# Keys of two tiles from one pass over the matrix blocks, turned as they are made, and the odd tile's projection from rounded parts

## The edit

The keys' product is turned round: a 128x128 block of M is the stationary, and the moving rows are the turned contexts of two tiles side by side, 256 columns. The result is `kwT` for both tiles at once, without a transpose, and ScalarE adds the bias as it evicts. An even iteration makes the first four blocks of key columns for both tiles of a pair (evicted to `kw_first`, moved to `kwT` later by a DMA), an odd one the last four. Both parts of M now come from DRAM, in sixteen units of the same size; the setup also stores the rounded part there. Both contexts of a pair are turned in the even iteration: that of the odd tile in the places in the loop over s where keys were turned, that of the even tile where contexts were turned before. The odd tile's projection is made of three products of rounded parts in place of one float32 product; its context is split on ScalarE (s = 4) and VectorE (s = 5). The iterations are unrolled in pairs.

```diff
+        UNITS = 16
+        m_ring = sb("m_ring", [P, SLOTS, 2, 2, P], F32R)
+        cT_hi = sb("cT_hi", [P, T, 2, P], F32R)
+        cT_lo = sb("cT_lo", [P, T, 2, P], F32R)
+        kwT = sb("kwT", [P, T, 2, P])
+        kw_first = sb("kw_first", [P, TS, 2, P])
+        c_odd = sb("c_odd", [P, D])
+        m_units = nc.dram_tensor("m_units", [2, TS, TS, P, 2, 2, P], F32, kind="Internal").ap()
...
+                            g = f_order[i // 2]
                             sp.wait_ge(copied, evicted_by_dve(n + 1))
-                            sp.dma_start(m_low[(i % 2) * T + f_order[i // 2]],
-                                         m_stage[:, i % STAGES, :].bitcast(F32)).then_inc(m_stored[i % STAGES], 16)
+                            sp.wait_ge(m_hi_made, i + 1)
+                            sp.dma_start(m_units[i % 2, :, g // 2, :, 0, g % 2, :].rearrange("f p c -> p f c"),
+                                         m_hi[:, g, columns(i)].rearrange("p (f c) -> p f c", f=TS).bitcast(F32)
+                                         ).then_inc(m_stored[i % STAGES], 16)
+                            sp.dma_start(m_units[i % 2, :, g // 2, :, 1, g % 2, :].rearrange("f p c -> p f c"),
+                                         m_stage[:, i % STAGES, :].rearrange("p (f c) -> p f c", f=TS).bitcast(F32)
+                                         ).then_inc(m_stored[i % STAGES], 16)
...
-        cT_hi = sb("cT_hi", [P, T, P], F32R)
-        cT_lo = sb("cT_lo", [P, T, P], F32R)
+        wqk_hi = sb("wqk_hi", [P, P], F32R)
+        wqk_lo = sb("wqk_lo", [P, P], F32R)
+        c_odd_hi = sb("c_odd_hi", [P, D], F32R)
+        c_odd_lo = sb("c_odd_lo", [P, D], F32R)
...
+        def of_pair(buf, j, h):
+            return buf[:, 4 * h:4 * h + 4, j, :]
+        def bank4(bank):
+            return bank[:, :].rearrange("p (t c) -> p t c", t=4)
+        def turned_contexts(k, n):
+            return 2 * k + n
...
-            for k in range(3):
-                body(k, True, k >= 1, k >= 2)
-            with engine.Fori(3, NB) as k:
-                body(k, True, True, True)
-            body(NB, False, True, True)
-            body(NB + 1, False, False, True)
+            for k in range(4):
+                body(k, k % 2, True, k >= 1, k >= 2)
+            with engine.Fori(4, NB - 1, 2) as k:
+                body(k, 0, True, True, True)
+                body(k + 1, 1, True, True, True)
+            body(NB, 0, False, True, True)
+            body(NB + 1, 1, False, False, True)
...
-                def low_unit(u):
-                    sp.dma_start(m_ring[:, u % SLOTS, :].bitcast(F32), m_low[u]).then_inc(m_loaded[u % SLOTS], 16)
-                def body(k, prepare, attend, chain):
+                def key_unit(part, u):
+                    sp.dma_start(m_ring[:, u % SLOTS, :, :, :].rearrange("p e g c -> p (e g c)").bitcast(F32),
+                                 m_units[part, u // TS, u % TS].rearrange("p e g c -> p (e g c)")
+                                 ).then_inc(m_loaded[u % SLOTS], 16)
+                def body(k, odd, prepare, attend, chain):
...
+                        sp.wait_ge(qk_done, nth(2, b - 1, 2))
+                        sp.dma_start(c_odd[:, :], ctx_[b + 1]).then_inc(c_odd_loaded, 16)
...
+                            key_unit(odd, u)
                     if prepare and attend:
                         sp.wait_ge(ffn_done, nth(2, c, 2))
-                        sp.wait_ge(cT_done, nth(2, b - 1, 2))
-                        sp.dma_start(c_in[:, :], ctx_[b]).then_inc(c_loaded, 16)
+                        if not odd:
+                            sp.dma_start(c_in[:, :], ctx_[b]).then_inc(c_loaded, 16)
                         sp.wait_ge(v_done, nth(2, b - 1, 2))
                         sp.dma_start(xn[:, :], x[b]).then_inc(xn_loaded, 16)
-                    if attend:
-                        sp.wait_ge(kwT_done, nth(2, a, 2))
+                    if attend and odd:
+                        sp.wait_ge(kw_ready, nth(2, a, 2))
+                        sp.wait_ge(sc1_done, nth(1, c, 1))
+                        sp.dma_start(kwT[:, 0:TS, :, :].rearrange("p f j s -> p (f j s)"),
+                                     kw_first[:, :, :, :].rearrange("p f j s -> p (f j s)")).then_inc(kw_moved, 16)
+                    if attend:
+                        sp.wait_ge(biased, nth(1, c, 1))
+                        sp.wait_ge(normed[1], nth(1, c, 1))
                         sp.dma_start(x1[:, :], x[a]).then_inc(x1_loaded, 16)
...
+                def turned_keys(a, odd, h):
+                    act.wait_ge(kw_unit_done, nth(16, a, 8 * h + 8))
+                    if odd:
+                        act.wait_ge(sc1_done, nth(1, a - 2, 1))
+                    else:
+                        act.wait_ge(kw_moved, nth(8, a, 0))
+                    for f in range(2 * h, 2 * h + 2):
+                        to = kwT[:, TS + f, :, :] if odd else kw_first[:, f, :, :]
+                        last = nc.scalar.activation(to.rearrange("p j s -> p (j s)"), acc[:, f * 2 * P:(f + 1) * 2 * P], ACT.Identity,
+                                                    bias=key_bias[:, TS * odd + f:TS * odd + f + 1])
+                    last.then_inc(kw_ready, 1)
+                def context_rounded(k, j, h, n):
+                    act.wait_ge(cT_done, turned_contexts(k, n))
+                    act.wait_ge(kw_unit_done, nth(16, k - 1, 16))
+                    nc.scalar.activation(of_pair(cT_hi, j, h), bank4(shared[h]), ACT.Identity).then_inc(cT_hi_ready, 1)
...
-                        act.wait_ge(kw_unit_done, nth(16, a, 8))
-                        act.wait_ge(biased, nth(1, a - 1, 1))
-                        nc.scalar.activation(kw[:, half(0)], acc[:, half(0)], ACT.Identity).then_inc(kw_ready, 1)
+                        turned_keys(a, 1 - odd, 0)
...
+                        if chain and prepare and not odd and s == 6:
+                            context_rounded(k, 1, 1, 1)
...
+                        if prepare and odd and s == 4:
+                            act.wait_ge(c_odd_loaded, nth(8, b, 8))
+                            act.wait_ge(qk_done, nth(2, b - 2, 2))
+                            nc.scalar.activation(c_odd_hi[:, :], c_odd[:, :], ACT.Identity).then_inc(c_odd_hi_ready, 2)
...
-                        if prepare and attend and s == 6:
+                        if prepare and attend and s == 6 and (odd or not chain):
                             normalize(0, b, xn, xn)
                         if chain and s == 6:
                             act.wait_ge(attnT_done, nth(1, c, 1))
                             act.wait_ge(att_done, nth(2, c - 1, 2))
                             nc.scalar.activation(attnT[:, :], shared[1][:, 0:P], ACT.Identity).then_inc(attnT_ready, 1)
+                        if chain and prepare and not odd and s == 6:
+                            context_rounded(k, 1, 0, 2)
+                            normalize(0, b, xn, xn)
...
-                def keys_turned(a, h):
-                    dve.wait_ge(sc1_done, nth(1, a - 1, 1))
-                    dve.wait_ge(kwT_done, nth(2, a, 2 - h))
-                    nc.vector.tensor_tensor(kwT[:, 4 * h:4 * h + 4, :], shared[h][:, :].rearrange("p (t c) -> p t c", t=4),
-                                            key_bias[:, 4 * h:4 * h + 4].unsqueeze(2).to_broadcast([P, 4, P]),
-                                            ALU.add).then_inc(kwT_ready, 1)
+                def context_remainder(k, j, h, n):
+                    dve.wait_ge(cT_hi_ready, turned_contexts(k, n))
+                    nc.vector.tensor_tensor(of_pair(cT_lo, j, h), bank4(shared[h]), of_pair(cT_hi, j, h).bitcast(F32),
+                                            ALU.subtract).then_inc(cT_lo_ready, 1)
...
-                        if attend and s in (4, 6):
-                            keys_turned(a, (6 - s) // 2)
+                        if chain and prepare and not odd and s in (5, 6):
+                            context_remainder(k, 1, 6 - s, s - 4)
+                        if prepare and odd and s == 5:
+                            dve.wait_ge(c_odd_hi_ready, nth(1, b, 1))
+                            dve.wait_ge(qk_done, nth(2, b - 2, 2))
+                            nc.vector.tensor_tensor(c_odd_lo[:, :], c_odd[:, :], c_odd_hi[:, :].bitcast(F32),
+                                                    ALU.subtract).then_inc(c_odd_lo_ready, 2)
...
-                            dve.wait_ge(cT_hi_ready, nth(2, b, h + 1))
-                            nc.vector.tensor_tensor(tile4(cT_lo, h), shared[h][:, :], tile4(cT_hi, h).bitcast(F32),
-                                                    ALU.subtract).then_inc(cT_lo_ready, 1)
+                    if prepare and not attend:
+                        context_remainder(k, 1, 1, 1)
+                        context_remainder(k, 1, 0, 2)
+                    if prepare and not odd:
+                        context_remainder(k, 0, 0, 3)
```

(128 more changed lines are left out.)

13 lines of the change are left out of this document (4 added, 9 removed).

## What the kernel has to compute

```python
def attention_1(x, init):            # DQK = 64, C = 128, T = 1024
    q = einsum('dc,bct->btd', Wq, init) + bq
    k = einsum('dc,bct->bdt', Wk, init) + bk[None, :, None]
    attention = softmax(einsum('btd,bds->bts', q, k), axis=-1)
    v = einsum('oc,bct->bto', Wv, x) + bv
    return einsum('bts,bsc->bct', attention, v)

def attention_2(text, features):
    Q = einsum('btx,dx->btd', text, Wq) + bq
    K = einsum('bpx,dx->bpd', features, Wk) + bk
    attn = softmax(einsum('btd,bpd->btp', Q, K) / sqrt(1024), axis=-1)
    return einsum('btp,bpd->btd', attn, features)

x = x + attention_1(_layernorm(x), ctx)
x = x + ffn_signs(_layernorm(x))      # weights' signs, scales routed over 8 experts
x = x + attention_2(_layernorm(x), ctx)
x = x + low_rank(_layernorm(x))       # 8 heads of rank 16
```

## The kernel as it stood

| | |
|---|---|
| time, median of 3 | 2148.87 us (2147.27 to 2150.97) |
| profiled execution | 2148.65 us, span 2146.7 us |
| TensorE busy | 2120.8 us (99%), 11479 products |
| TensorE weight loads busy | 1665.8 us (78%) |
| VectorE busy | 1852.8 us (86%) |
| ScalarE busy | 1161.2 us (54%) |
| GpSimd busy | 263.8 us (12%) |
| TensorE on the chain that ended last | 91% |
| DMA | 254.03 MB, 118 GB/s |
| granted TensorE clock | 0.997 |

### Its profile

The page is one execution under the profiler, slowest core; times in us unless marked ns, Lnnn a source line. Parts: engine busy times, 40 slices in busy tenths (PEclk is TensorE's granted clock), DMA queues, the critical chain, the costliest instruction groups (busy, mean ns, idle before and its releaser), DMA issues.

```text
span 2146.7 us, 35672 instructions
## 1 busy us (share of the span) xinstructions
PE 2120.8 (99%) x11479; PEld 1665.8 (78%) x11479; DVE 1852.8 (86%) x3097; ACT 1161.2 (54%) x1722; POOL 263.8 (12%) x306
## 2 busy tenths in 40 slices
PE   9989999999999999999999999999999999999998
PEld 7867777777777777787777778777777777777776
DVE  8268898988888998888898988889898888899884
ACT  4145555655555565555555655555566555555542
POOL 0011111111101110111111111111111110111010
PEclk9999999999999999999999999999999999999999
DMA  6344343233443323334332333434323344332320
GB/s 215 146 157 128 118 135 103 93 119 127 127 135 119 112 93 107 127 127 137 117 127 100 95 127 117 137 121 133 107 88 117 127 127 137 117 119 93 100 69 30
DMA packets 110874, 254.03 MB, mean 118 GB/s; under 512 B 12976, under 2 KB 14272, under 8 KB 110848
## 3 DMA queue, kind: packets, MB, share of 16 engines
q1 hardware_dynamic: 110848, 253.69, 36.5%
HBM read 215.89 MB, written 20.97 MB: 110 GB/s over the span
## 4 chain that ended last, share of the span: by engine, by line
PE 91%; DVE 1%; ACT 1%; issue 1%; DMA 0%; POOL 0%; DVEq 0%; POOLq 0%; ACTq 0%
PE acc L1239 17%; PE shared L1168 7%; PE scores L1188 6%; PE acc L1199 6%; PE shared L1213 6%; PE acc L1202 6%; PE acc L1200 6%; PE shared L1214 6%; PE scores L1228 5%; PE scores L1227 5%; PE shared L1428 3%; PE shared L1354 3%; PE scores L1174 3%; PE scores L1377 3%; PE scores L1384 1%; PE scores L1404 1%
## 5 line engine op out<-in xcount | busy, mean ns | idle before, releaser
L1033 DVE TENSOR_TENSOR p_lo<-prob,p_hi 128x1024 fp32r<-128x1024 f32 x256 | 312.5, 1221 | 103.7 <-ACT p_hi L805 85.9
L798 ACT ACTIVATE prob<-scores 128x1024 f32<-128x1024 f32 x256 | 260.6, 1018 | 236.6 <-PE scores L1228 185.4
L901 DVE TENSOR_REDUCE neg_max<-scores 128x1 f32<-128x1024 f32 x256 | 307.0, 1221 | 42.1 <-PE scores L1188 35.6
L704 POOL TENSOR_TENSOR rstd<-var_eps,minus_half 128x1 f32<-128x1 f32 x128 | 126.9, 992 | 1732.0 <-DVE var_eps L891 1732.0
L805 ACT ACTIVATE p_hi<-prob 128x1024 fp32r<-128x1024 f32 x256 | 271.2, 1059 | 42.8 <-PE acc L1239 38.6
L1199 PE MATMUL acc<-m_hi,cT_hi 128*128 128x512 f32 x512 | 217.5, 425 | 0.9 <-DVE x L935 0.9
L1213 PE MATMUL shared<-signT,y_hi 128*128 128x512 f32 x512 | 204.5, 399 | 2.2 <-ACT oscale L787 2.2
L1227 PE MATMUL scores<-q_hl,k_hh 128*128 128x512 f32 x512 | 201.4, 393 | 1.9 <-DVE q_m L1015 1.5
L1202 PE MATMUL acc<-m_ring,cT_hi 128*128 128x512 f32 x512 | 202.9, 396 | 0.0
L1200 PE MATMUL acc<-m_hi,cT_lo 128*128 128x512 f32 x512 | 202.4, 395 | 0.0
L1228 PE MATMUL scores<-q_m,k_l 128*128 128x512 f32 x512 | 202.2, 395 | 0.0
(11 more groups left out here) (241 smaller groups left out, 4211.6 us busy)
## 6 DMA issues: line engine op xcount, KB each, us to landing
m_ring<-m_low SPq DMA_DIRECT2D x512, 256.0 KB, 3.1
c_in<-in_ctx SPq DMA_DIRECT2D x32, 512.0 KB, 3.3
xn<-in_x SPq DMA_DIRECT2D x32, 512.0 KB, 4.1
x<-in_x SPq DMA_DIRECT2D x32, 512.0 KB, 3.2
c_val<-in_ctx SPq DMA_DIRECT2D x32, 512.0 KB, 3.6
out_x<-oscale SPq DMA_DIRECT2D x32, 512.0 KB, 3.0
q_m<-q_hl SPq DMA_DIRECT2D x32, 256.0 KB, 3.1
k_hh<-k_hh SPq DMA_DIRECT2D x32, 256.0 KB, 3.5
```

Of the source, the lines that this page charges most:

```text
L901: nc.vector.tensor_reduce(neg_max[:, t:t + 1], scores[t % 2][:, :], AX_X, ALU.max, negate=True).then_inc(row_max, 1)
L1033: nc.vector.tensor_tensor(p_lo[s % 2][:, :], prob[s % 2][:, :], p_hi[s % 2][:, :].bitcast(F32), ALU.subtract).then_inc(p_lo_ready, 1)
```

## On the chip

Run time went up by 1.1%.

The changed kernel takes 2172.17 us (2171.72 to 2172.5), 1.1% more than before: the ratio is 1.011, 95% interval 1.0093 to 1.0128. The profiled execution has a span of 2169.8 us, 23.1 us over the one before, at the same granted clock (0.998).

The account below looks back on a forecast made before the run. The prediction took TensorE to bound the kernel, 2120.8 of 2146.7 us busy. It summed 2149 + 7 (key products) - 5 (spared work) + 3 (even iterations) + 3 (start) = 2157 us, range 2125 to 2195.

Parts of the forecast that it names:

- The even iterations would lose 3 us in all to a rounding ahead of the last exponential: Even iterations: ScalarE rounds half a context ahead of the last exponential, delaying the copy of the denominators; plus 3 us.
- A key product of 256 columns costs 0.119 us against 0.233 for 512, which adds 7 us: Key products: 192 of 256 columns per pair replace 96 of 512, adding 0.46 us a pair, 7 us over 16 pairs.
- The fear of a fixed 0.02 us per product: Key products: main uncertainty, a fixed part in each product's time; at 0.02 us the kernel would take 2180 us or more.
- TensorE is spared 39 us, nearly all of which turns into waiting for the copy: Sixteen key transposes and a cheaper odd projection spare 2.4 us a pair; TensorE waits for VectorE's denominators' copy, gaining only 5 us.
- the 0.3 counted: Odd iteration's loop over key blocks: the gain in us a pair expected to reach the end, 5 us in all.
- If VectorE is not what binds there, the kernel takes 2113 us: Odd loop over key blocks: rival keeping all 39 us with free narrow products, 2113 us; no own chance, faster 0.28.
- The second context at the start adds 3 us: Start of the kernel: a second context is needed there, counted as plus 3 us.

## Afterwards

### Why the kernel became slower, and where the forecast of plus 8 us was right and wrong

**The main cause.** In even iterations ScalarE's list had the normalisation of the next tile moved behind the eviction of the turned attention, and a rounding of a context half placed beside it, both ahead of the last exponential of the attention. That exponential starts 2.37 us after the attention's transpose instead of 0.76, and VectorE's copy of the softmax denominators, for which TensorE must wait, is late with it: the stretch up to it, from the transpose of the row maxima, grew from 34.47 to 36.06 us in fifteen iterations, 24 us. With only the normalisation put back in its old place the kernel took 2156.0 us instead of 2172.2; with the rounding cut to one column in 128 as well, 2151.0 us. The 1.6 us an iteration are made up of 1.12 us for the place of the normalisation and 0.49 us for the rounding.

ScalarE had that time free before only because the normalisation filled a gap in which TensorE turned the attention. The Trainium skill, "TensorE: Matmul & The Clock Gate", section "Architectural detail: the array is 16× 32×32, not 1× 128×128", says that ScalarE and VectorE take their queues strictly in order; the trace agrees, with 0.73 us of idle time in front of the eviction while the normalisation stood behind it. With the normalisation back in front it ran 0.51 us ahead of the attention's transpose, so it had been ready.

**The forecast, step by step.**

- *The even iterations would lose 3 us in all to a rounding ahead of the last exponential.* This step failed. The place was right, a late exponential that delays the copy, but the loss measured 24 us. The forecast priced only the rounding, and that too low: at 0.49 us an iteration it is some 7 us (with it cut to a sliver that still takes 0.19 us, the stretch fell from 34.95 to 34.65). The larger part it put at nothing: it did not follow where the diff puts the normalisation, which costs 1.1 us an iteration (36.06 against 34.95 us with it put back), some 16 us.
- *A key product of 256 columns costs 0.119 us against 0.233 for 512, which adds 7 us.* The price was right, six take 0.71 us. By the distances between starts the key products of an iteration take 12.12 us against 11.93, which is 6 us in 32 iterations. The stretch that holds them did not grow (27.49 and 27.66 us against 27.59), as the transposes and scores between them took 0.3 us less in even and 0.1 us less in odd iterations; why isn't shown. The fear of a fixed 0.02 us per product fell: the cost went nearly with the columns. The Trainium skill, "TensorE: Matmul & The Clock Gate", section "Back-to-back issue gap", gives 262 cycles for a single product of 256 columns, which is an estimate of 0.109 us at 2.4 GHz; here the products follow each other at 0.118 to 0.120 us, and the measurement decides.
- *TensorE is spared 39 us, nearly all of which turns into waiting for the copy.* Right that it turns into waiting, but in the odd iterations, where it lies, TensorE waited 1.42 us for p_lo, VectorE's remainder of a block of exponentials, and 0.61 us for the copy. TensorE's busy time fell by 34.5 us. The chain from the attention's transpose over ScalarE's exponential and VectorE's remainder, residual and statistics to the copy took 7.73 us before, and TensorE's own work between the same points nearly as long (7.65 us, with VectorE's part cut short). Of what was spared, only the four transposes ahead of that chain, 0.44 us a pair, could reach the end in an odd iteration. The odd stretch shrank by 0.11 us, less than the 0.3 counted, since the splitting of the odd context lengthened the chain to 8.05 us; with the odd tile's projection in float32 again it was 7.72 and the kernel took 2166.5 us.
- *If VectorE is not what binds there, the kernel takes 2113 us.* That it binds is shown from both sides. With normalisation and projection both put back the kernel took 2150.2 us, the time before, though a pair still has sixteen transposes, 2 us, less. They all lie in the odd iteration; 0.42 us of them reached the end, the rest stood as a wait for the copy (1.11 us on the product, more on its weight load). In even iterations, with the rounding still there, TensorE waited 0.39 us. With two of VectorE's statistics on the way to the copy shortened, 0.9 us, the kernel then took 2131.1 us, and the same cut in the kernel before the change gave 2146.3 against 2147.3 us.
- *The second context at the start adds 3 us.* The direction is right, the size isn't settled. The first row-maxima transpose comes at 145.05 instead of 140.95 us, 4.1 later, and 2.3 us are a wait for that context's load. But in the kernel before with shortened statistics, whose start is the same, it came at 143.93 us. The end gains 2.4 us, which the forecast had not: about 1 us where the keys' transposes are gone in the last attention, while the 1.4 us behind the last denominators (54.06 against 55.46 us) are no doing of the change, as that same kernel has 54.11 us there.

The sum of the two profiled spans: 4.1 at the start, 21.4 over the 29 iterations in between (1821.45 against 1800.01 us), minus 2.4 at the end, 23.1 us. The forecast of 2157 us had the direction and its range held the time, but the change was three times as large as said, for the step on the even iterations.

### What to carry to other kernels

An engine at 99% is not alone on the path when another engine's chain ends at the same place: time the chain between the two points where the busy engine hands over and takes back, and count of its spared work only what lies outside. On an engine with an ordered queue, where an instruction stands can matter more than how long it is (here 1.12 us an iteration for the place of one, 0.49 us for a new one): a diff that keeps the same work but moves an instruction out of a gap behind a wait must be priced with the instruction's whole length, for everything behind it. At 55% busy, ScalarE cost this kernel 24 us.

### What the runs showed of the hardware

With a weight load of its own for each, a float32r product of 256 columns costs little more than half of one of 512 (0.118 to 0.120 against 0.233 us), so the doubled number of loads for the keys was nearly hidden; the loads' busy time rose only from 78% to 80% of the span. Three float32r products of 512 columns in place of one float32 product, twice, took some 1.48 us against 1.81 us for the float32 form before; six at 0.233 would be 1.40. The 1.48 are counted from 1048.15, since the float32 pass ahead of them starts at 1047.72 and each such pass takes 0.43 us, to the next product at 1049.63.
